# Reordering projection, squares and normalisation of k in the even tiles of a local-attention stream

### Which function is being tuned?

```python
def attn_layer(x, Wqkv, qs, ksc, Wo):        # 16 heads of 64, windows of 32 tokens
    q, k, v = split(x @ Wqkv)
    q = l2norm(q) * qs
    k = l2norm(k) * ksc
    q = q * cos * scale + rotate_half(q) * sin * scale
    k = k * cos / scale + rotate_half(k) * sin / scale
    return local_attention(q, k, v) @ Wo     # each window sees itself and the one before

def ffn_layer(x, g, bln, W1, b1, W2, b2):
    a, gate = split(layernorm(x, g, bln) @ W1 + b1)
    return a * gelu(gate) @ W2 + b2

for i in range(6):
    x = attn_layer(shift_tokens(x), ...) + x
    x = ffn_layer(shift_tokens(x), ...) + x
```

### Which lines change?

On even tiles TensorE's projection of k for tile d + 3 is cut into its two halves, one ahead of turned k and one behind it, both ahead of v's projection. ScalarE's squares of k for tile d + 2 go behind the copies of the turned context. VectorE's normed k goes ahead of the diagonal and the row sums. Odd tiles keep their order. On all tiles GpSimd's wait for the turned k of the tile before stands behind the product `k_cos` and no longer ahead of it.

```diff
@@ -1179,10 +1179,12 @@
                     pool.wait_ge(s_qn, 2 * n + 4)
                     if exists(u, d - 1):
                         pool.wait_ge(s_rk, n)
-                        pool.wait_ge(s_f, filled_by_pair(TK_, u, d - 1, 1))
                         pool.sem_inc(M["passed"], 1)
                     nc.gpsimd.tensor_tensor(rc[:], kn[:], rot_l[:, 2, ds(tile(u, d) % QT, 1), :].to_broadcast([P, BH, BD]),
                                             ALU.mult).then_inc(s_sin, 1)
+                    if exists(u, d - 1):
+                        pool.wait_ge(s_f, filled_by_pair(TK_, u, d - 1, 1))
+                        pool.sem_inc(M["passed"], 1)
                     for a in range(2):
                         nc.gpsimd.tensor_tensor(
                             rs[:, :, H2 * a:H2 * (a + 1)], kn[:, :, H2 * (1 - a):H2 * (2 - a)],
@@ -1430,10 +1432,15 @@
                                 pe.sem_inc(M["passed"], 1)
                         if exists(u, d + 1):
                             turn_q(u, d + 1)
+                        if d == 0 and exists(u, d + 3):
+                            project(u, d + 3, 1, (0,))
+                        if exists(u, d + 1):
                             turn_k(u, d + 1)
+                        if d == 0 and exists(u, d + 3):
+                            project(u, d + 3, 1, (1,))
                         if exists(u, d + 2):
                             project_v(u, d + 2)
-                        if exists(u, d + 3):
+                        if d == 1 and exists(u, d + 3):
                             project(u, d + 3, 1)
                         if d == 1 and two is not None:
                             pe.wait_ge(s_xn, two + 1)
@@ -1549,7 +1556,7 @@
                 def pair(u):
                     one, two = (behind(u, k) for k in (1, 2))
                     for d in range(PAIR):
-                        if exists(u, d + 2):
+                        if d == 1 and exists(u, d + 2):
                             squares(u, d + 2, 1)
                         if exists(u, d + 3):
                             stage(u, d + 3)
@@ -1557,6 +1564,8 @@
                             nc.scalar.activation(warm[:], M["eps"][:], ACT.Exp)
                         if exists(u, d - 1):
                             turned_out(CT_, u, d - 1, lambda c: ct[:, c, :])
+                        if d == 0 and exists(u, d + 2):
+                            squares(u, d + 2, 1)
                         if exists(u, d):
                             exps(u, d)
                             turned_out(PT_, u, d, lambda c: pt[:, c, :])
@@ -1784,12 +1793,15 @@
                             norms(u, d + 2, NORMS if var else 2 * BH)
                         elif var:
                             newton(Steps(dve, s_3, 12 * (two - (GROUPS_B - 3))), 2 * BH, NORMS)
+                        if ahead and even:
+                            normed_k(u, d + 2)
                         if var:
                             diagonal(two)
                         if exists(u, d):
                             row_sums(u, d)
+                        if ahead and not even:
+                            normed_k(u, d + 2)
                         if ahead:
-                            normed_k(u, d + 2)
                             scaled_q(u, d + 2)
                         if exists(u, d):
                             context(u, d)
```

### What does the profiler show before the change?

One profiled execution on the slowest core, in us unless ns is written; L12 is line 12 of the kernel. 1 busy time (PEld: TensorE's weight loads), 2 busy tenths in 40 slices (PEclk: granted clock), 3 DMA queues, 4 the chain that ended last, 5 costly groups with the idle time before them and its releaser, 6 DMA issues. The chain is left out here.

```text
span 3596.0 us, 109691 instructions
## 1 busy us (share of the span) xinstructions
PE 2803.5 (78%) x41202; PEld 1925.8 (54%) x41203; DVE 2917.4 (81%) x5798; ACT 2977.3 (83%) x5825; POOL 805.5 (22%) x574
## 2 busy tenths in 40 slices
PE   5276666666666666667999999999999999999986
PEld 3144444444444444454666666666666666666664
DVE  5899999999999999977677777777777777777773
ACT  3999999999999999956787878777877778787874
POOL 0000000000000000004434343434344434434440
PEclk7555555555555555569999999999999999999998
DMA  0000000000000000102222222222222222222221
GB/s 23 6 8 8 8 8 7 6 7 7 7 8 8 8 8 8 38 17 57 55 55 72 62 55 69 59 60 56 73 55 58 70 59 65 50 74 53 65 49 36
DMA packets 93508, 134.37 MB, mean 37 GB/s; under 512 B 32512, under 2 KB 34688, under 8 KB 92928
## 3 DMA queue, kind: packets, MB, share of 16 engines
q1 hardware_dynamic: 93312, 131.89, 15.0%
HBM read 20.62 MB, written 1.05 MB: 6 GB/s over the span
## 5 line engine op out<-in xcount | busy, mean ns | idle before, releaser
L371 PE MATMUL ps<-q_stack,k_stack 72*128 72x128 bf16 x2048 | 417.7, 292 | 293.2 <-ACT exps_t_a L438 290.2
L423 ACT ACTIVATE junk_act<-scores,points 128x1024 bf16<-128x1024 f32 x512 | 582.2, 1147 | 34.7 <-DVE points L500 34.7
L371 PEld LDWEIGHTS ps<-q_stack,k_stack 72*128 72x128 bf16 x2048 | 278.2, 137 | 382.1 <-issue 367.7
L1505 ACT ACTIVATE exps_b<-ps,less_max,rnorm_q_scaled 128x64 f32<-128x64 f32 x1536 | 465.6, 443 | 19.2 <-DVE less_max L1667 17.9
L1184 POOL TENSOR_TENSOR k_cos<-k_normed,rotary_scaled 128x1024 f32<-128x1024 f32 x96 | 226.4, 2358 | 897.8 <-PE ps L1267 679.2
L373 PE MATMUL ps<-minus_ident,drops 128*128 128x128 bf16 x2048 | 423.9, 295 | 0.0
L358 PE MATMUL ps<-k_stack,q_stack 72*128 72x512 bf16 x512 | 232.4, 573 | 225.8 <-DVE scores L470 206.2
L1248 PE MATMUL ps<-w_qkv,x_tile 128*128 128x512 f32 x768 | 385.0, 605 | 14.2 <-DVE k_normed L1654 7.1
L657 POOL COPY v_head<-v_a 128x64 f32<-128x64 f32 x32 | 7.6, 238 | 1506.5 <-PE ps L386 1479.6
L470 DVE TENSOR_SCALAR_CACHE_REDUCE scores<-ps 128x1024 f32<-128x1024 f32 x256 | 309.8, 1218 | 37.6 <-PE ps L358 36.5
L438 ACT ACTIVATE exps_t_a<-ps 128x512 f32<-128x512 f32 x512 | 280.0, 593 | 38.9 <-PE ps L373 38.9
(11 more groups left out here) (208 smaller groups left out, 6498.2 us busy)
## 6 DMA issues: line engine op xcount, KB each, us to landing
v_windows<-v_tok SPq DMA_DIRECT2D x1536, 64.0 KB
w_qkv<-b_wqkv SPq DMA_DIRECT2D x18, 512.0 KB, 3.6
q_stack<-w_qkv SPq DMA_DIRECT2D x288, 16.0 KB
k_stack<-b_tables SPq DMA_DIRECT2D x288, 16.0 KB
w_o<-b_wo SPq DMA_DIRECT2D x6, 512.0 KB, 3.6
w<-b_w SPq DMA_DIRECT2D x6, 341.0 KB, 3.1
w<-b_w SPq DMA_DIRECT2D x6, 192.0 KB, 2.9
x<-x_t SPq DMA_DIRECT2D x1, 1024.0 KB, 4.9
```

The source lines that it names most:

```text
L371: nc.tensor.matmul(out, ks[:, n % SLOTS, P * c:P * (c + 1)], qs[:, n % SLOTS, P * j:P * (j + 1)], start=True, stop=False)
L423: nc.scalar.activation(junk_a[:, j % 2, :], S[:, g, j, :], ACT.Sign, bias=at, accum_out=cnt[:, g, k, j:j + 1]).then_inc(s_ct, 1)
L1505: ins = nc.scalar.activation(pe_[:, h, :], ps[:, at:at + 2 * WIN], ACT.Exp, bias=less[:, h:h + 1], scale=rq[:, d % 2, h:h + 1])
```

### How fast was the old version?

| | |
|---|---|
| time, median of 3 runs | 3596.79 us (3595.0 to 3599.38) |
| profiled execution: time, span | 3597.72 us, 3596.0 us |
| granted TensorE clock, whole span | 0.802 of full speed |
| busy share of PE, DVE, ACT, POOL | 78%, 81%, 83%, 22% |
| one pair of tiles, from GpSimd's `x_layer_normed` at 2499.78 us to the next at 2539.52 us | 39.74 us |
| squares of q or k, ScalarE L1482 | 1022 ns each |
| half of a projection of q or k, TensorE L1248, in two passes | 0.94 us (4 passes in 1.88 us at 2507.22 us) |
| k_normed, VectorE L1654 | 1182 ns each |

### What was predicted before the run?

A chain across TensorE and ScalarE between successive tiles' softmax exponentials was taken to bound the kernel; 0.75 us x 46 pairs = 35 us off 3597 gave 3562 us, predicted as 3563 us, range 3545 to 3590.

### What happened to the run time?

Faster: a run takes 1.4% less time than it did.

| | before | after |
|---|---|---|
| time, median | 3595.89 us (3588.66 to 3599.38, 4 runs) | 3548.26 us (3546.45 to 3550.73, 4 runs) |
| ratio of after to before | | 0.9862, 95% interval 0.9845 to 0.9879 |
| profiled execution: time, span | 3597.72 us, 3596.0 us | 3549.83 us, 3548.0 us |
| granted TensorE clock, whole span | 0.802 | 0.800 |
| even exponentials to odd exponentials | 18.00 us (2517.00 to 2535.00) | 16.90 us (2536.78 to 2553.68) |

The change took 47.6 us off. A pair of tiles fell from 39.73 to 38.60 us, and 1.10 us of these 1.13 lie between the even tile's exponentials and those of the odd tile. 1.13 us over the 43 pairs in which TensorE waited for the context copy is 49 us.

What follows compares the result with a forecast made beforehand.

Steps and rivals of the forecast that it cites:

- The context copy: TensorE's 0.64 us wait: with k's squares behind the copy, it comes 0.7 us sooner; 0.5 us a pair saved.
- The halves of k's projection: TensorE around turned k: halves of 0.94 us fill waits of 0.25 and 0.20 us; the 0.45 us mostly not passed on.
- A gain in the odd tile: VectorE starts earlier in the odd tile, whose turned exponentials wait for centred x: 0.25 us, an estimate.
- The sooner normed k: VectorE's normed k, 1.18 us ahead of diagonal and row sums, has to let the first half start at once.
- GpSimd's moved wait: On GpSimd, moving the wait takes about 2 us from its own lag and nothing from the path.

### Why was the prediction right in direction and range, and short by over a quarter?

The kernel went from 3595.89 to 3548.26 us; forecast were 3563 us with 3545 to 3590. The main cause is that the way from an even tile's exponentials to the odd tile's got 1.10 us shorter (18.00 to 16.90 us), by two parts that add up. The squares of k moved alone took 18 us off (3579.61 us; the kernel before took 3597.22 us beside this run and the next). All but the squares, that is the halves of k's projection, the sooner normed k and GpSimd's moved wait, took 29 us off (3568.30 us). This second part needs its two helpers: with either the sooner normed k or GpSimd's moved wait undone, 39 us or more of the whole gain are gone. The forecast had the first part right and counted the second, larger one as almost nothing. So that the time still fell into the range, 3 us inside its lower end, is in part luck.

- **The context copy.** The step said that with the squares behind it TensorE loses its 0.64 us wait, the turned exponentials come sooner and the even exponentials start as they did: 0.5 us a pair. With that move alone the way between the two exponentials was 0.48 us shorter, and the way from the odd exponentials to the next even ones stayed at 21.7 us. Its gain held. Only the copy itself came 0.5 us sooner against the exponentials and not 0.7 us (1.36 us ahead of them before, 1.86 us after).
- **The halves of k's projection: the term that was mis-sized.** It said that TensorE stands 0.25 and 0.20 us around turned k, so the halves save 0.45 us there, start v's projection 1.4 us later, and pass almost nothing on, since ScalarE's v copies lead to the odd exponentials. The waits on the matmul rows were too small. The weight-load rows had 0.49 and 0.44 us, and from turned q to the masks TensorE got 0.99 us faster (6.23 to 5.24 us). By distances from start to start the halves cost 0.87 + 0.86 = 1.73 us and filled 0.42 + 0.48 = 0.90 us. So v's projection started only 0.83 us later behind turned q (3.52 us, not 2.69), and the second v copy 0.72 us later behind it. Of ScalarE's 1.33 us of gaps behind that copy 0.6 us were then left to be saved: without the squares' move the halves and their two helpers brought 0.60 us a pair. That ScalarE becomes the limit was right; it now runs 4.14 us without a gap up to the odd exponentials.
- **A gain in the odd tile.** It said that VectorE's earlier start makes centred x ready sooner and brings 0.25 us. It brought 0.03 us. VectorE was free sooner, but then waited 0.92 us for TensorE's output projection, behind which centred x stands, and that projection starts 1.22 us behind the odd exponentials in both kernels. Centred x thus ended 4.78 us behind them instead of 4.87. The price of 0.25 us was sound: with GpSimd's wait moved alone the output projection started 0.85 us behind the exponentials, centred x ended in time, and the way to the next even ones was 21.45 us and not 21.73.
- **The sooner normed k.** The step said that it must let the first half start at once. This step held: normed k ended 0.28 us ahead of the half. With it put back behind the row sums the kernel took 3614.79 us, 18 us more than the kernel before.
- **GpSimd's moved wait: the step that was wrong.** It said that the wait takes nothing from the path. With it put back the kernel took 3587.46 us, 39 us more. The other parts bring the odd tile's maximum forward into GpSimd's 2.35 us sum (`k_sin` + `k_cos`). VectorE's small `less_max`, which hands the scaled maximum to the exponentials in 0.18 us, is then held for 1.75 us, to that sum's end; the exponentials wait 0.93 us for it. With the wait still back but the sum cut in four, the time was 3549.19 us. Moved alone in the kernel before, the wait changed nothing (ratio 1.0005, 0.9992 to 1.0019).

The sum of 0.75 us a pair was thus 1.13 us: 0.48 us for the copy where 0.5 us was counted, 0.6 us for the halves where almost nothing was counted, and 0.03 us in the odd tile where 0.25 us was counted. It held for 43 pairs, and 46 were counted.

### What carries over to other kernels?

Measure a bubble of TensorE from start to start, or on its weight loads, before pricing what could fill it: here the matmul rows showed half of it. When a change brings forward a small VectorE operation on the path, look which GpSimd operation runs at its new time; a long one can be moved or cut into pieces. A part that is worth nothing alone can carry most of a gain in company, so a change of several parts is read by taking each one out, not by adding each one in.

### What did the runs show of the hardware?

Small VectorE operations were held until GpSimd's operation beside them ended. `less_max`, with two operands in SBUF, ended within 0.04 us of GpSimd's operation twice, from 0.18 us to 1.75 us beside a sum of 2.35 us and to 0.59 us beside a product of 0.73 us. `rnorm_q_scaled` in the changed kernel took 1.08 us instead of 0.17 us and ended at 2547.40 with `k_cos` (2547.38). The maximum, which reads PSUM, took 1.23 us beside the running sum, as always. It goes both ways: GpSimd's four quarter sums took 3.77 us beside `q_rotated` and 2.78 us where VectorE left them alone. The Trainium skill, "SBUF — State Buffer", section "Who interferes with whom", states that a VectorE instruction with two SBUF inputs contends with a GpSimd instruction that reads SBUF. The Trainium skill, same page, section "Summary: rules for kernel authors", states that of such a pair the second to issue is blocked until the first finishes; the traces agree (`less_max` started 0.63 us behind the sum, took 1.75 us and ended 0.03 us behind it).

The end of a matmul row lay behind what TensorE needed. Eight turns of q are shown with 1.09 us, yet the next matmul started 0.92 us behind their start once nothing held it. The Trainium skill, "Perfetto Trace Analysis", section "Tensor Engine Instruction (MATMUL, LD_WEIGHTS)", says that the profiler computes that end and does not observe it; the trace agrees, with a shown wait of 0.25 us where the start-to-start distances differ by 1.34 - 0.92 = 0.42 us.
